# First-layer neighbour sums moved into the adjacency build, and the first layer's MLP as one pipeline over 25 tiles

### Which function is being tuned?

```python
h = relu(layernorm(x))
agg = segment_sum(h[src], dst)            # neighbour sums
h = (1 + eps) * h + agg                   # 3125 x 128
h = h @ W1 + b1                           # 3125 x 512
h = layernorm(h) * ln_g + ln_b
x = x + gelu(h) @ W2 + b2
# then, each on relu(layernorm(x)) and added to x: three graph convolutions,
# two attention steps with a product, two graph convolutions
```

### What does the change do?

The sums of the first four blocks of destinations are taken within the build: since edges are sorted by destination, a block's columns are final after chunk 188, 264, 320 or 368, and its 100 matmuls are spread over the 50, 48, 38 or 25 chunks from 196, 272, 328 or 380 on. The normalised h is split within the build as well. Finished sums are stored to DRAM and loaded again behind the build. A check in the preparation sends edge lists that would break the order to the slow general path. PSUM banks for chunks go from eight to six. Behind the build TensorE sums the fifth block, with MLP steps from its fifth source tile on; the 25 tiles' MLP is one unrolled pipeline: in step n the hidden product of tile n + 1, the transposes of tile n - 2 and the output of tile n - 3; VectorE normalises two tiles on and adds to x four tiles on. The degree matmuls stand between the last 25 MLP steps. Cut to its core:

```diff
-BANKS = 8
+BANKS = 6
+TURNED = (6, 3)
+OUT_BANK = (7, 2)
...
-HT_AT = TILES - 5
+MLP_LAG = 4
...
+COMPLETE = (188, 264, 320, 368)
+AGG_FROM = (196, 272, 328, 380)
+AGG_CHUNKS = (50, 48, 38, 25)
+AGG_LAG = 4
+EARLY_BLOCKS = len(COMPLETE)
...
+    MLP_STEPS = [(step, n - back) for n in range(-1, TILES + 3)
+                 for step, back in (("hidden", -1), ("transpose", 2), ("output", 3)) if 0 <= n - back < TILES]
...
+    def agg_chunk(b, tt):
+
+        return AGG_FROM[b] + tt * AGG_CHUNKS[b] // TILES
...
         sp.dma_start(beta, t["L0_gnn_ln_b"].rearrange("o (k p) -> p (o k)", p=P),
                      allow_slow_non_contiguous=True).then_inc(s_w, 16)
         sp.dma_start(brow[:, 0, :], t["L0_gnn_b2"].partition_broadcast(P).rearrange("p a b -> p (a b)")).then_inc(s_w, 16)
+        for b in range(EARLY_BLOCKS - 1):
+            store_aggregate(b)
+        sp.wait_ge(s_ast[0], 16 * 2)
+        sp.wait_ge(s_ast[1], 16)
+        sp.wait_ge(s_acc, BUILT)
+        sp.dma_start(w1, t["L0_gnn_W1"]).then_inc(s_w1, 16)
+        load_aggregate(0).then_inc(s_al0, 16)
+        sp.dma_start(w2, t["L0_gnn_W2"].rearrange("(k p) f -> p k f", p=P)).then_inc(s_w, 16)
+        for b in range(1, EARLY_BLOCKS - 1):
+            load_aggregate(b).then_inc(s_al, 16)
+        store_aggregate(EARLY_BLOCKS - 1)
...
+        for g in range(TILES):
+            hidden_powers(g)
+            if g > BT and (g - 3) % BT == 0:
+                norm_power(1, (g - 3) // BT - 1)
...
-                done = act.activation(G[:, tt, :], G[:, tt, :], ACT.Relu, bias=shift[:, tt:tt + 1],
-                                      scale=rstd[:, tt:tt + 1])
-                if tt % BT == BT - 1:
+                c, q = divmod(tt, BT)
+                if c >= 2 and q == 0:
+                    act.wait_ge(s_parts, c - 1)
+                done = act.activation(stage[c % 2][:, q * D:(q + 1) * D], G[:, tt, :], ACT.Relu,
+                                      bias=shift[:, tt:tt + 1], scale=rstd[:, tt:tt + 1])
+                if q == BT - 1:
                     done.then_inc(s_h, 1)
+                    act.wait_ge(s_h, c + 1)
+                    act.activation(part_block(0, c, 0), stage[c % 2], ACT.Copy, scale=LN_SCALE).then_inc(s_hi, 1)
+            for b in range(EARLY_BLOCKS):
+                if k <= AGG_FROM[b] - AGG_LAG < k + m:
+                    act.wait_ge(s_hTp, b + 1)
+                    act.wait_ge(s_misc, 2)
+                    act.wait_ge(s_parts, BLOCKS)
+                    if b >= 2:
+                        act.wait_ge(s_ast[b % 2], 16)
+                    act.activation(stage[b % 2], pflat[:, 6 * 512:6 * 512 + BW], ACT.Copy, scale=one_eps)\
+                        .then_inc(s_hT, 1)
 
         def flat(v):
             return v.rearrange("p t f -> p (t f)")
...
+        def gelu(g):
+
+            act.wait_ge(s_hnT, g + 1)
+            if g >= 2:
+                act.wait_ge(s_o, g)
+            for k in range(4):
+                last = act.activation(gels[g % 2][:, k, :], psum[:, TURNED[g % 2], k * P:(k + 1) * P], ACT.Gelu,
+                                      bias=beta[:, k:k + 1], scale=gamma[:, k:k + 1])
+            last.then_inc(s_gel, 1)
...
+        def turn_h(c, bank):
+
+            for q in range(BT):
+                for k in range(PARTS):
+                    last = pe.matmul(pflat[:, bank * 512 + q * P:bank * 512 + (q + 1) * P],
+                                     parts_of(0)[:, c, k, q, :], ident16, start=(k == 0), stop=(k == PARTS - 1))
+            last.then_inc(s_hTp, 1)
+
+        def first_sums(c, bank, tt):
+
+            for h in range(2):
+                for k in range(PARTS):
+                    last = pe.matmul(psum[:, bank + h, 0:HALF], parts_of(0)[:, tt // BT, k, tt % BT, :],
+                                     A[:, tt, c * BW + h * HALF:c * BW + (h + 1) * HALF],
+                                     start=(tt == 0 and k == 0), stop=(tt == TILES - 1 and k == PARTS - 1))
+                if tt == TILES - 1:
+                    last.then_inc(s_agg, 1)
+
+        def early_sums(b, tt):
+            if tt == 0:
+                pe.wait_ge(s_hT, b + 1)
+                pe.wait_ge(s_acc, UNIT_OF[COMPLETE[b] - 1] + 1)
+            first_sums(b, 6, tt)
+
+        for k in range(CHUNKS):
+            u = UNIT_OF[k]
+            first, m = UNITS[u]
+            pe.wait_ge(s_hk, k + 1)
+            if k == first and u >= BANKS:
+                pe.wait_ge(s_cnt, u - BANKS + 1)
+            pe.matmul(psum[:, u % BANKS, 0:KEYS], hot_slo[:, k % HOTS // GROUP, :, k % GROUP], hot_key[:, k % HOTS, :],
+                      start=(k == first), stop=(k == first + m - 1)).then_inc(s_out, 1)
+            for b in range(EARLY_BLOCKS):
+                if k == AGG_FROM[b] - AGG_LAG:
+                    pe.wait_ge(s_parts, BLOCKS)
+                    pe.wait_ge(s_aggT, 2 + 2 * b)
+                    turn_h(b, 6)
+                for tt in range(TILES):
+                    if agg_chunk(b, tt) == k:
+                        early_sums(b, tt)
+        for tt in range(TILES):
+            if agg_chunk(EARLY_BLOCKS - 1, tt) >= CHUNKS:
+                early_sums(EARLY_BLOCKS - 1, tt)
+
...
+        def mlp(step, g):
+
+            m, q = divmod(g, BT)
             if step == "hidden":
-                pe.wait_ge(s_aggT, 2 * m + 4)
-
-                if q >= 2:
+                if g == 0:
+                    pe.wait_ge(s_w1, 16)
+                    pe.wait_ge(s_al0, 16)
+                elif q == 0:
...
+                pe.matmul(psum[:, 4 + g % 2, :], agg_all[:, g * P:(g + 1) * P], w1, start=True, stop=True)\
                     .then_inc(s_hp, 1)
             if step == "transpose":
                 pe.wait_ge(s_hn, g + 1)
-                pe.wait_ge(s_gel, g + 1)
+                if g == 0:
+                    pe.wait_ge(s_aggT, 2 + 2 * EARLY_BLOCKS)
+                if g == 1:
+                    pe.wait_ge(s_hT, BLOCKS)
+                if g >= 2:
+                    pe.wait_ge(s_gel, g)
                 for k in range(4):
-                    last = pe.transpose(psum[:, 6, k * P:(k + 1) * P], hid[:, q % 2, k * P:(k + 1) * P], ident)
+                    last = pe.transpose(psum[:, TURNED[g % 2], k * P:(k + 1) * P], hid[g % 3][:, k * P:(k + 1) * P],
+                                        ident)
                 last.then_inc(s_hnT, 1)
             if step == "output":
+                if g == 0:
+                    pe.wait_ge(s_w, 16 * 6)
+                if g == 1:
+                    pe.wait_ge(s_hT, BLOCKS)
                 pe.wait_ge(s_gel, g + 2)
...
-                pe.wait_ge(s_xn, g + 1)
+                if g >= 2:
+                    pe.wait_ge(s_xn, g)
                 for k in range(4):
-                    last = pe.matmul(psum[:, 7, 0:D], gel[:, k, :], w2[:, k, :], start=(k == 0), stop=(k == 3))
+                    last = pe.matmul(psum[:, OUT_BANK[g % 2], 0:D], gels[g % 2][:, k, :], w2[:, k, :], start=(k == 0), stop=(k == 3))
                 last.then_inc(s_o, 1)
...
-        for q in range(-1, BT + 2):
-            for step, back in (("output", 2), ("hidden", -1), ("transpose", 1)):
-                if 0 <= q - back < BT:
-                    mlp(BLOCKS - 1, step, q - back)
-            for tt in range((q + 1) * DEG_TILES, min((q + 2) * DEG_TILES, TILES)):
+        pe.wait_ge(s_acc, BUILT)
+        pe.wait_ge(s_cnt, BUILT)
+        turn_h(BLOCKS - 1, 2)
+        for tt in range(TILES):
+            first_sums(BLOCKS - 1, 0, tt)
+            if tt >= MLP_LAG:
+                mlp(*MLP_STEPS[tt - MLP_LAG])
+        for n in range(TILES - MLP_LAG, len(MLP_STEPS)):
+            mlp(*MLP_STEPS[n])
+            tt = n + TILES - len(MLP_STEPS)
+            if tt == 0:
+                pe.wait_ge(s_aggT, 2 * BLOCKS + 2)
+            if tt >= 0:
                 degrees(tt)
...
         link(dve.tensor_reduce(span, rel, AX.XY, ALU.max))
+        link(dve.tensor_reduce(lowest, base, AX.X, ALU.min))
+        link(dve.tensor_scalar(too_early, lowest, least_due, float(WIN), ALU.is_lt, ALU.mult))
+        link(dve.tensor_tensor(span, span, too_early, ALU.max))
+        link(dve.tensor_scalar(base, base, least_due, None, ALU.max))
...
+        def aggregated(b, out, h, bank):
+
+            dve.wait_ge(s_hT, b + 1)
+            for half in range(2):
+                cols = slice(half * HALF, (half + 1) * HALF)
+                dve.wait_ge(s_agg, 2 * b + 1 + half)
+                dve.scalar_tensor_tensor(out=out[:, cols], in0=psum[:, bank + half, 0:HALF], scalar=1.0 / LN_SCALE,
+                                         in1=h[:, cols], op0=ALU.mult, op1=ALU.add).then_inc(s_aggT, 1)
...
-            for step in range(BLOCKS + lag):
-                if normal and 1 <= step <= BLOCKS:
+                c, q = divmod(u - H_FIRST - BT + 1 - REST_LAG, BT)
+                if q == 0 and 0 <= c < BLOCKS:
+                    dve.wait_ge(s_hi, c + 1)
```

(259 more changed lines are left out.)

77 lines of the change are left out of this document (15 added, 62 removed).

### Where does the old version spend its time?

One profiled execution on the slowest core, in us unless ns is written; L12 is line 12 of the kernel. 1 busy time (PEld: TensorE's weight loads), 2 busy tenths in 40 slices (PEclk: granted clock), 3 DMA queues, 4 the chain that ended last, 5 costly groups with the idle time before them and its releaser, 6 DMA issues.

```text
span 1489.2 us, 21101 instructions
## 1 busy us (share of the span) xinstructions
PE 1293.6 (87%) x5884; PEld 714.6 (48%) x5884; DVE 981.8 (66%) x3067; ACT 525.7 (35%) x940; POOL 66.2 (4%) x67
## 2 busy tenths in 40 slices
PE   3766777598985999999699999998999999749998
PEld 1221111166653777776354545444454554337775
DVE  8998888744554433344488888885988888653332
ACT  7556777622224101000343333332333333430100
POOL 2000000001112000000200000000000000020000
PEclk9996555599998999999699999999999999969999
DMA  5000000033441000010713433350233331780011
GB/s 164 1 1 1 1 0 1 15 129 128 189 191 23 1 0 1 18 27 0 162 32 77 77 77 70 70 124 14 62 78 77 73 69 36 314 299 1 0 36 34
DMA packets 193717, 99.53 MB, mean 67 GB/s; under 512 B 161544, under 2 KB 186351, under 8 KB 193647
## 3 DMA queue, kind: packets, MB, share of 16 engines
q1 hardware_dynamic: 193646, 98.74, 23.6%
HBM read 29.13 MB, written 25.36 MB: 37 GB/s over the span
## 4 chain that ended last, share of the span: by engine, by line
PE 71%; DVE 17%; issue 5%; ACT 4%; DVEq 3%; POOL 0%; DMA 0%; SPq 0%; ACTq 0%
PE psum L824 26%; PE psum L979 18%; PE psum L989 18%; DVE adjacency L1196 7%; DVE arena L1169 4%; PE psum L909 2%; DVEq L1196 2%; PE psum L842 1%; DVEq L1185 1%; ACT adjacency L608 1%; PE psum L960 1%; PE psum L848 1%; PE psum L854 1%; DVE arena L1301 1%; DVE arena L1299 1%
## 5 line engine op out<-in xcount | busy, mean ns | idle before, releaser
L824 PE MATMUL psum<-adjacency,arena 128*128 (+1 forms) x3000 | 433.4, 302 | 40.5 <-issue 18.0
L824 PEld LDWEIGHTS psum<-adjacency,arena 128*128 128x128 f16 x3000 | 292.5, 99 | 171.0 <-issue 54.1
L979 PE MATMUL psum<-arena 128*128 (+1 forms) x700 | 307.1, 541 | 1.4 <-ACT arena L731 1.4
L989 PE MATMUL psum<-adjacency,arena 128*128 128x448 f32 x700 | 300.2, 538 | 3.4 <-DVE adjacency L1501 3.4
L780 PE MATMUL psum<-arena 125*128 125x500 f16 x400 | 189.9, 524 | 82.0 <-DVE arena L1169 75.1
L1501 DVE CUSTOM_DVE_ANT_0 adjacency<-adjacency 128x448 f32<-128x448 f32 x350 | 213.7, 622 | 19.6 <-PE psum L979 9.1
L1494 DVE CUSTOM_DVE_ANT_0 adjacency<-adjacency,psum 128x448 f32<-128x448 f16 x350 | 214.7, 616 | 9.7 <-PE psum L979 6.2
L746 ACT ACTIVATE adjacency<-adjacency,arena 128x448 f32<-128x448 f32 x350 | 197.3, 654 | 44.4 <-DVE arena L1518 44.4
L989 PEld LDWEIGHTS psum<-adjacency,arena 128*128 128x128 f32 x700 | 132.2, 189 | 133.6 <-issue 112.5
L619 ACT ACTIVATE arena<-psum 128x500 f16<-128x500 f32 x276 | 161.7, 587 | 95.1 <-PE psum L780 45.4
L979 PEld LDWEIGHTS psum<-arena 128*128 128x128 f32 x700 | 129.0, 189 | 122.9 <-issue 107.9
(11 more groups left out here) (169 smaller groups left out, 789.7 us busy)
## 6 DMA issues: line engine op xcount, KB each, us to landing
adjacency_by_src<-adjacency SPq DMA_DIRECT2D x5, 4000.0 KB, 12.8
adjacency<-adjacency_by_src SPq DMA_DIRECT2D x2, 8800.0 KB, 24.9
adjacency<-adjacency SPq DMA_DIRECT2D x1, 4000.0 KB, 17.2
x_after_l<-arena SPq DMA_DIRECT2D x10, 320.0 KB, 5.1
arena<-x_after_l SPq DMA_DIRECT2D x10, 320.0 KB, 3.5
arena<-in_x SPq DMA_DIRECT2D x8, 320.0 KB
adjacency<-adjacency_by_src SPq DMA_DIRECT2D x1, 2400.0 KB, 10.6
out<-arena SPq DMA_DIRECT2D x4, 320.0 KB, 2.5
```

The source lines that it names most:

```text
L824: last = pe.matmul(psum[:, bank, 0:HALF], parts_of(p)[:, tt // BT, k, tt % BT, :], A[:, tt, ds(c * BW + h * HALF, HALF)], start=start, sto ...
L979: pe.matmul(psum[:, j % SBANKS, 0:SW], HT[:, j * P:(j + 1) * P], HT[:, ds(c * SW, SW)], start=True, stop=True).then_inc(s_s, 1)
L989: pe.matmul(psum[:, 5 + b, 0:SW], H[:, j, :], Z[b][:, j, :], start=(j == 0), stop=(j == TILES - 1))\
```

### How long did it take before?

| what | value |
|---|---|
| time, median of 3 | 1491.53 us (1491.22 to 1493.55) |
| profiled execution, its time and span | 1491.23 us, 1489.2 us |
| busy, whole span: PE, DVE, ACT | 1293.6, 981.8, 525.7 us |
| last addition of the build into A ends at | 294 us |
| VectorE, mean of one: one-hot of a chunk (L1169), of four places (L1164), addition into A (L1196) | 0.344, 0.418, 0.417 us |
| VectorE, mean of one in the MLP: bias (L1299), statistics (L1301), normalisation (L1307), addition to x (L1324) | 0.692, 0.695, 0.547, 0.289 us |
| VectorE, rest of a block of h (L1268); half a block of sums (L1285) | 0.825, 0.492 us |
| ScalarE, copy of a unit (L619); one GELU of 128 columns (L678) | 0.587, 0.457 us |
| TensorE, 8 degree matmuls of a tile (40 in 2.27 us, L886) | 0.45 us |

### Faster or slower?

New time over old: 0.963, so faster.

The changed kernel takes 1437.07 us (1435.45 to 1439.33) against 1492.07 us before: ratio 0.963 (0.9615 to 0.9648), 55 us faster. Its profiled execution has a span of 1433.6 us, 55.6 us less than the 1489.2 us before.

What follows compares the result with a forecast made beforehand. VectorE was taken to bound the build, hiding the 400 matmuls; 55 us gained behind the build (116 instead of 171) less 9 us added within it gave about 46 us, so 1,445 us, between 1,429 and 1,464.

Steps and rivals of the forecast that it cites:

- Sums hide in the build: In the build: 400 matmuls, about 54 us, hide behind VectorE; the build pays about 9 us in all.
- the rests of h: In the build on VectorE: five rests made there, given 4.1 us by the table.
- Clock: TensorE in the build: extra work lifts the granted clock from 0.50, as in the stretch from 40 us, at 0.96.
- the rival of 1,496 us: Clock stays at 0.50, 400 matmuls take about 109 us, build grows about 60 us; chance of slower 0.03.
- "busier" stretch: Kernel before, from 40 us: TensorE clock at 0.96, taken as the sign that extra work lifts the clock.
- the rows: Profile rows the forecast cited for the clock: per 20 us of the build, VectorE busy 17.6, TensorE 14.4 at 0.50.
- Time per matmul: Neighbour sums on TensorE: 32 matmuls in 4.35 us, so 400 need about 54 us.
- Behind the build: From the build's end to the last normalisation: 116 us instead of 171, a gain of 55.
- The start: Start of the stretch behind the build, before the MLP steps: given 6 us.
- the draining: End of the MLP pipeline behind the build, after the last six tiles with degrees: given 13 us.
- Loop of a tile: MLP behind the build: normalisation, turning, output, addition, statistics take 3.6 us, 3.9 with block statistics, against 4.23 before.
- The share of the block statistics: MLP loop behind the build: statistics of every fifth tile lift a tile from 3.6 to 3.9 us.

### Why was the prediction right, and which of its terms were off?

The forecast was 1,445 us and 46 us of gain; 1437 us and 55 us were measured, inside its range of 1,429 to 1,464. The main cause is that TensorE's 400 matmuls of neighbour sums now run beside VectorE's one-hot work. With the sums alone put back behind the build the kernel took 1495.2 us, 58 us more; with the sums in the build and an MLP that empties after each block, close to the old order, it took 1450.6 us, 41 us less than before. The new pipeline with the sums between its steps was not run; how much of the 58 us that order would hide is not shown.

- **Sums hide in the build: right.** The forecast gave the build 9 us more; it ends 5.7 us later, of which 1.7 come from the preparation, 2.9 up to the 43rd addition, where the rests of h are made (forecast at 4.1), and 1.1 from the stretch with the sums. The three blocks of sums that VectorE takes out of PSUM there were forecast at 2.9 us; with the sums taken out, the build ended 1.4 us earlier.
- **Clock: right, and the rival of 1,496 us did not come.** That rival had the lower clock stay through the sums. Where they run it was 0.98 (120 to 134 us), 0.88 (190 to 200 us) and 1.00 (240 to 260 us, where it had been 0.50), mostly the level of 2.4 GHz; in a gap between two blocks it was 0.57 (166 to 184 us) and then 0.50 (184 to 190 us), that is 1.2 GHz, and the following block began at that level without holding VectorE: from the last addition before it to 200 us the build fell back by 0.1 us against the kernel with the sums taken out. The forecast took the rise from an earlier, "busier" stretch of the kernel before, from 40 to 80 us at 0.96. That stretch has more matmuls (88 in 40 us against 24 in 20 us from 260 us on), but TensorE's busy share hardly differs, 0.74 and 0.72. So the rows allowed this step and did not settle it.
- **Time per matmul: right.** Sums at the higher clock were taken at 32 in 4.35 us, 0.136 us each; put back behind the build, a hundred took 13.58 us. The Trainium skill's page "TensorE: Matmul & The Clock Gate", section "Back-to-back issue gap", gives columns / 2.4 + 2.5 ns as the gap of an isolated matmul at the full clock, from which we estimate 136 ns for 320 columns; the trace agrees. For a sustained stream of weight loads and matmuls the same section of the Trainium skill gives about 81 ns at 128 columns and about 131 ns at 512; the stream here, with a weight load to each matmul, took longer, 136 ns at 320 columns, and the measurement decides.
- **Behind the build: too long by 7.5 us, with misses on both sides.** The forecast said 116 us from the last addition of the build to the last statistics of x; 108.5 us were measured (299.72 to 408.23). The start took 4.0 us where 6 were given, the 21 MLP steps with the fifth block's sums 28.0 us (303.70 to 331.69) where 33 were given, and the 29 steps without other matmuls, nearly ten tiles, 33.3 us (to 365.03) where 38 were given; the 25 steps with degree matmuls and the draining took 43.2 us where 26 and 13 were given. The part behind those statistics grew by 0.8 us, so that the whole stretch shrank by 61.3 us, 6 more than the 55 forecast. The 33, 13 and 6 us had been given without a working; ten tiles at 3.9 us are 39 and six at 4.2 us are 25, not 38 and 26, two slips that cancel.
- **Loop of a tile: right path, too long.** The loop from normalisation through turning, output, addition and statistics was the right one, but 2.98 us long instead of 3.6. The output was sized at 1.16 us, from a row in which it followed a wait for GELU; behind its transposes it takes 0.91 us. Statistics and normalisation follow each other at 0.60 and 0.46 us where 0.70 and 0.55 were added, and the gaps are 0.06 us instead of 0.2. In the steps with the fifth block's sums the output takes 0.89 us as well, and such a tile 3.81 us.
- **Not foreseen: loads of x at the block edges.** The one buffer for x is filled only after the last addition of a block, and 3.76, 4.22 and 4.82 us of that load stand on the chain at the later edges; why it takes longer from edge to edge is not shown. Without the four loads, the first block of x standing in for the others, the kernel took 1430.7 us, 6 us less; at the end of the first layer 3.5 us less. That these loads made up for part of what the loop was oversized by is luck: without them the forecast would have been 14 us too high by the medians instead of 8. The share of the block statistics, 0.3 us a tile or 1.5 us an edge in the sum, was about right: with the bias of x an edge took 1.8 us more than the loop.
- **The long lags bring nothing.** The forecast credited the shorter tile to the new loop as a whole, with its lags of two and four tiles. With one and two tiles of lag the loop is 3.19 us and the kernel took 1431.9 us, 5 us less; the first addition then comes 3 us sooner after the first bias. What the unbroken pipeline brings is that it doesn't empty: with the same short lags and an emptying after each block, 1450.6 us, 18.7 us more. With the 400 sums run alone behind the build, the new pipeline was no faster than the kernel before.

### What carries over to other kernels?

Work of an engine that is ahead of the bound should go where another engine sets the pace, as soon as its data are final: 400 matmuls cost 1.4 us beside a VectorE that was the bound, and run alone behind it they put the MLP off by 56 us. A pipeline over blocks should not empty at block edges, and a longer lag must save more than its filling costs: lags of two and four tiles instead of one and two saved 0.2 us a tile where nothing else ran between the steps, and cost 3 us of filling. When a step's time is read from a trace, see whether it stood behind a wait there.

### What did the runs show of the hardware?

A product of four matmuls (eight records) took 1.16 us on the chain right after a wait for ScalarE and 0.91 us right behind other TensorE work. In the build, TensorE's mean clock from 240 to 260 us was 0.50 with the sums taken away and 1.00 with them. Between two blocks of sums, with chunk matmuls alone, it was 0.57 (166 to 184 us) and then 0.50 (184 to 190 us), where the next block's first sums ran.
